# Opening of an eight-core graph network: x loaded twice by halves on two queues, the weights of most heads behind the first scores

**Profile.** One profiled execution on the slowest core, in us unless ns is written; L12 is line 12 of the kernel. 1 busy time (PEld: TensorE's weight loads), 2 busy tenths in 40 slices (PEclk: granted clock), 3 DMA queues, 4 the chain that ended last, 5 costly groups with the idle time before them and its releaser, 6 DMA issues. The chain is left out here.

```text
span 396.9 us, 7598 instructions; the slowest of 8 cores (394.7 to 396.9 us)
## 1 busy us (share of the span) xinstructions
PE 360.5 (91%) x2959; PEld 232.0 (58%) x2959; DVE 280.4 (71%) x449; ACT 227.9 (57%) x442; POOL 185.3 (47%) x106
## 2 busy tenths in 40 slices
PE   4768999999999999999998897887999998999792
PEld 3435766666666767576676664576343443655681
DVE  2298978998889988899898216954314895326775
ACT  2257776877786877868687553883210202016983
POOL 1076646464645645565655004630692466900410
PEclk9999999999999999999999999999899999999898
DMA  6930000000000000001000000000900000000001
GB/s 154 327 63 13 4 26 2 29 2 0 29 2 13 17 1 29 2 2 27 2 29 2 2 0 0 2 2 2 159 0 0 2 0 0 2 2 1 2 2 27
DMA packets 16341, 9.70 MB, mean 24 GB/s; under 512 B 13242, under 2 KB 14386, under 8 KB 16306
## 3 DMA queue, kind: packets, MB, share of 16 engines
q1 hardware_dynamic: 16306, 9.22, 9.3%
HBM read 8.92 MB, written 0.29 MB: 23 GB/s over the span
## 5 line engine op out<-in xcount | busy, mean ns | idle before, releaser
L787 POOL TENSOR_SCALAR st_floor_l<-st_tiles 128x1024 bf16<-128x1024 f32 x36 | 130.7, 3629 | 118.0 <-DVE st_tiles L547 118.0
L682 ACT ACTIVATE st_tiles<-st_tiles,st_neg_max 128x1024 f32<-128x1024 f32 x72 | 82.8, 1150 | 51.4 <-DVE st_neg_max L560 51.4
L547 DVE TENSOR_TENSOR st_tiles<-st_S,graph 128x1024 f32<-128x1024 f32 x72 | 85.4, 1219 | 23.6 <-PE st_S L388 23.4
L398 PEld LDWEIGHTS st_turn<-ident,st_tiles 128*128 128x128 f32 x576 | 61.3, 140 | 39.2 <-ACT st_tiles L682 36.5
L398 PE MATMUL st_turn<-ident,st_tiles 128*128 128x128 f32 x576 | 75.1, 280 | 9.2 <-ACT st_tiles L682 7.2
L689 ACT ACTIVATE turned<-st_turn 128x512 f32<-128x512 f32 x144 | 74.1, 598 | 6.8 <-PE st_turn L398 6.8
L388 PE MATMUL st_S<-st_keys,st_queries 64*128 64x512 f32 x256 | 63.6, 615 | 2.8 <-DVE st_tiles L547 2.8
L430 PEld LDWEIGHTS st_mix<-turned,x_cur 128*64 128x64 f32 x1024 | 55.9, 137 | 14.0 <-ACT turned L689 9.3
L430 PE MATMUL st_mix<-turned,x_cur 128*64 128x128 f32 x1024 | 62.6, 275 | 0.0
L560 DVE CUSTOM_DVE_ANT_0 st_tiles<-st_tiles,st_floor_e 128x1024 f32<-128x1024 f32 x36 | 43.9, 1220 | 0.1
L560 DVE CUSTOM_DVE_ANT_0 st_tiles<-st_tiles,st_floor_l 128x1024 f32<-128x1024 f32 x36 | 43.8, 1217 | 0.0
(11 more groups left out here) (223 smaller groups left out, 405.1 us busy)
## 6 DMA issues: line engine op xcount, KB each, us to landing
graph<-in_adj SPq DMA_DIRECT2D x8, 512.0 KB, 11.2
st_scale<-row_scratch SPq DMA_DIRECT2D x14, 128.0 KB, 2.9
la_w<-in_L_gnn_weight SPq DMA_DIRECT2D x4, 256.0 KB, 5.6
head_w<-in_L_gnn_Wh SPq DMA_DIRECT2D x2, 256.0 KB, 6.1
turned<-in_L_gnn_weight SPq DMA_DIRECT2D x2, 256.0 KB, 5.6
x_cur<-in_x SPq DMA_DIRECT2D x2, 128.0 KB, 4.9
st_out_w<-in_L_gnn_W_out SPq DMA_DIRECT2D x1, 256.0 KB, 12.6
out<-x_cur SPq DMA_DIRECT2D x4, 64.0 KB, 1.7
```

What stands on the lines that cost most here:

```text
L398: last = pe.transpose(bank[:, at(0, j, P)], tiles[:, t % RING, at(0, g * TPH + j, P)], k["ident"][:, :])
L547: dve.tensor_tensor(tiles[:, t % RING, :], S[:, side, :], k["graph"][:, i, :], ALU.mult).then_inc(taken[side], 1)
L682: act.activation(tiles[:, t % RING, :], tiles[:, t % RING, :], ACT.Exp, bias=neg_max[:, u % 4, i:i + 1], scale=-1.0, accum_out=row_sum[:, ...
L787: pool.tensor_scalar(floor_l[:, p % 2, :], tiles[:, late(p) % RING, :], 0.0, NEG_HEADS, ALU.is_equal, ALU.mult).then_inc(floor_l_in, 1)
```

**Timings so far.**

| | before |
|---|---|
| time, median of 3 (lowest, highest) | 400.44 us (400.37, 427.14) |
| the profiled execution, its own time | 398.69 us |
| its span on the slowest core | 396.9 us |
| PE, DVE, ACT, POOL busy | 91%, 71%, 57%, 47% |
| PE, DVE busy in 16 to 20 us | 1.83, 2.45 of 4 us |
| PE, DVE busy in 25 to 30 us | 3.88, 4.99 of 5 us |
| PE, DVE busy in 40 to 50 us | 10.00, 9.76 of 10 us |
| turning x, eight transposes (9.25 us in) | 1.97 us |
| the gram products of heads 0 to 4, ten matmuls with a wait (5.71 us in) | 2.39 us |
| mean granted TensorE clock, dies 0 and 1 | 0.984, 0.986 |
| read from HBM | 8.92 MB |

**Reference program.**

```python
def gat_layer(x, graph, W, b):
    h = x @ W
    s = jnp.einsum('bnd,bmd->bnm', h, h) * graph
    s = jnp.where(s == 0.0, NEG_INF, s)
    a = jax.nn.softmax(s, axis=2)
    return jnp.einsum('bnm,bmd->bnd', a, h) + b
heads = jax.vmap(lambda W, b: gat_layer(flow_x, graph, W, b))(Wh, bh)   # 8 heads, Wh (8, 64, 128)
x = _layernorm(x + _L0_gnn_ref(x, adj, ...), axis=-1)                   # x (8, 1024, 64), adj (1024, 1024)
x = _layernorm(x + _L1_gnn_ref(x, adj, ...), axis=-1)
x = _layernorm(x + _L2_gnn_ref(x, adj, ...), axis=-1)
x = _layernorm(x + _L3_gnn_ref(x, adj, ...), axis=-1)
```

**Change tried.** x goes straight into `paired`, each half of the nodes in two copies, one issued by SyncE and one by ScalarE. Behind it SyncE loads the weights of heads 0 and 1 and four graph tiles, ScalarE the weights of heads 2 to 7; the table load of ScalarE follows in the same block. The second copy of the weights and x in its own layout come after the other graph tiles. There are two gram groups instead of three; the second is turned and multiplied behind the first score, and ScalarE takes its results. VectorE takes the first half of the turned x. The eight transposes of the identity ahead of the query are gone.

```diff
+FIRST_TILES = (TPH, 0, 1, TPH + 1)
...
@@ -73,13 +76,22 @@
         cleared, ident_made, dup_made = sem("cleared"), sem("ident_made"), sem("dup_made")
         block = local.enter_context(nc.Block())
 
+        xv, gv = x.rearrange("(t p) c -> p t c", p=P), adj.rearrange("(t p) m -> p t m", p=P)
+
         @block.sync
         def _(sync):
-            sync.dma_start(head_w[at(0, 0, C)], Wh.rearrange("h c d -> c h d")).then_inc(w_in[0], 16)
             for half in range(2):
-                sync.dma_start(x_cur.rearrange("p (t h) c -> p t h c", h=2)[:, :, half, :],
-                               x[at(0, half, HALF)].rearrange("(t p) c -> p t c", p=P)).then_inc(x_in, 16)
-            sync.dma_start(head_w[at(0, 1, C)], Wh.rearrange("h c d -> c h d")).then_inc(w_in[1], 16)
+                sync.dma_start(paired[:, at(0, half, TPH), 0, :], xv[:, at(0, half, TPH)]).then_inc(x_in[half], 16)
+            sync.dma_start(head_w[at(0, 0, C), 0:2, :], Wh[0:2].rearrange("h c d -> c h d")).then_inc(w_in[0], 16)
+            for t in FIRST_TILES:
+                sync.dma_start(k["graph"][:, t, :], gv[:, t]).then_inc(graph_in[t], 16)
+
+        @block.scalar
+        def _(act):
+            for half in range(2):
+                act.dma_start(paired[:, at(0, half, TPH), 1, :], xv[:, at(0, half, TPH)]).then_inc(x_in[half], 16)
+            act.dma_start(head_w[at(0, 0, C), 2:HEADS, :], Wh[2:HEADS].rearrange("h c d -> c h d")).then_inc(w_in[2], 16)
+            act.preload_act_table_set("natural_log_exp_and_others")
 
         @block.gpsimd
         def _(pool):
...
@@ -120,7 +132,7 @@
     END = BASE[-1] + 2 * STEPS_IN + 1
     RING = 5
 
-    GROUPS = [(0, 2), (2, 5), (5, HEADS)]
+    GROUPS = [(0, 2), (2, HEADS)]
 
     def group_of(h):
         return next(g for g, (first, end) in enumerate(GROUPS) if first <= h < end)
@@ -261,15 +273,13 @@
 
         mixed, scale = sb("mixed", [P, HALF]), sb("scale", [P, HALF])
 
-        parts = sb("parts", [P, N])
+        parts = paired.rearrange("p t a c -> p (t a c)")
         inv_parts, pick_at = sb("inv_parts", [P, 2, NT], F32R), sb("pick_at", [2 * NT, TPH, 2])
         inv_t, pick = sb("inv_t", [2 * NT, P], F32R), sb("pick", [2 * NT, TPH, P], F32R)
         inv_rows = sb("inv_rows", [NT, 2, P])
 
-        paired = parts.rearrange("p (t a c) -> p t a c", a=2, c=C)
         values = scale.rearrange("p (t c) -> p t c", c=C)
         rest_in = sem("rest_in")
-        graph_in = [sem(f"graph_in{t}") for t in range(NT)]
         w_turned, w_taken, grams_mm, grams_in = sem("w_turned"), sem("w_taken"), sem("grams_mm"), sem("grams_in")
         turn_full = [sem(f"turn_full{n}") for n in range(3)]
         turn_free = [sem(f"turn_free{n}") for n in range(3)]
@@ -280,11 +290,11 @@
         inv_in, inv_split, pick_in = sem("inv_in"), sem("inv_split"), sem("pick_in")
         rows_stored, scale_in = sem("rows_stored"), sem("scale_in")
         y_biased, y_leaky = sem("y_biased"), sem("y_leaky")
-        paired_in = sem("paired_in")
+        x_cur_in = sem("x_cur_in")
         block = local.enter_context(nc.Block())
 
-        w_banks = [S[:, 0, 0:HALF], S[:, 0, HALF:N], S[:, 1, 0:HALF]]
-        gram_banks = [S[:, 1, HALF:N], S[:, 0, 0:HALF], mix[:, :]]
+        w_banks = [S[:, 0, 0:HALF], mix[:, :]]
+        gram_banks = [S[:, 1, HALF:N], mix[:, :]]
         wt = weights_t[:, 1, 0, :].rearrange("p (h d) -> p h d", h=HEADS)
         gv = adj.rearrange("(t p) m -> p t m", p=P)
         graph_order = [tile_of(t)[1] for p in range(STEPS_IN) for t in (late(p), early(p))]
@@ -306,10 +316,23 @@
             engine.wait_ge(turn_full[bank], use)
             return turn[:, bank, :], turn_free[bank]
 
+        def turned_weights(g):
+            first, end = GROUPS[g]
+            return w_banks[g][:, 0:(end - first) * C].rearrange("p (h c) -> p h c", c=C).unsqueeze(2).broadcast_to([P, end - first, 2, C])
+
+        def gram_products(g):
+            first, end = GROUPS[g]
+            return gram_banks[g][:, 0:(end - first) * C].rearrange("p (h c) -> p h c", c=C)
+
         @block.sync
         def _(sync):
             for t in graph_order:
-                sync.dma_start(k["graph"][:, t, :], gv[:, t]).then_inc(graph_in[t], 16)
+                if t not in FIRST_TILES:
+                    sync.dma_start(k["graph"][:, t, :], gv[:, t]).then_inc(graph_in[t], 16)
+            for half in range(2):
+                sync.dma_start(x_cur.rearrange("p (t h) c -> p t h c", h=2)[:, :, half, :],
+                               x[at(0, half, HALF)].rearrange("(t p) c -> p t c", p=P)).then_inc(x_cur_in, 16)
+            sync.dma_start(head_w[at(0, 1, C)], Wh.rearrange("h c d -> c h d")).then_inc(w_in[1], 16)
             sync.dma_start(head_b[:, :], bh.rearrange("h d -> d h"), allow_slow_non_contiguous=True).then_inc(rest_in, 16)
             sync.dma_start(out_w[:, :, :], W_out.rearrange("(h d) o -> d h o", d=HID)).then_inc(rest_in, 16)
             sync.dma_start(bias[:, :], b_out.unsqueeze(0).broadcast_to([P, C])).then_inc(rest_in, 16)
@@ -339,7 +362,7 @@
             def query(u):
                 places = [bank_for("query", u, half) for half in range(2)]
                 if kind(u) == HEAD:
-                    pe.wait_ge(grams_in, group_of(head_of(u) + 1) + 1)
+                    pe.wait_ge(grams_in, 1 if u == 0 else len(GROUPS))
                     for half in range(2):
                         wait_taken(pe, "x_t", 0, half)
                     for n, (bank, full) in enumerate(places):
@@ -353,14 +376,19 @@
                     for half, (bank, full) in enumerate(places):
                         pe.matmul(bank, k[f"dup{half}"][:, :], sums[:, :], start=True, stop=True).then_inc(full, 1)
 
-            def turn_x(u):
-                for half in range(2):
-                    pe.wait_ge(paired_in, half + 1)
-                    bank, full = bank_for("x_t", u, half)
-                    for t in range(TPH):
-                        last = pe.transpose(bank[:, at(0, t, P)], paired[:, half * TPH + t].rearrange("p a c -> p (a c)"),
-                                            k["ident"][:, :])
-                    last.then_inc(full, 1)
+            def turn_x_half(half):
+                pe.wait_ge(x_in[half], 32)
+                bank, full = bank_for("x_t", 0, half)
+                for t in range(TPH):
+                    last = pe.transpose(bank[:, at(0, t, P)], paired[:, half * TPH + t].rearrange("p a c -> p (a c)"),
+                                        k["ident"][:, :])
+                last.then_inc(full, 1)
+
+            def turn_w(g):
+                first, end = GROUPS[g]
+                for h in range(first, end):
+                    last = pe.transpose(w_banks[g][:, at(0, h - first, C)], head_w[0:C, h, :], k["ident"][0:C, 0:C])
+                last.then_inc(w_turned, 1)
 
             def turn_sums(u):
                 bank, full = bank_for("values", u, 0)
@@ -419,6 +447,7 @@
 
                     if u == 0:
                         pe.wait_ge(grams_in, len(GROUPS))
+                        pe.wait_ge(x_cur_in, 32)
                     wait_count(pe, mixed_in, u)
                     if kind(u) == OUTPUT:
                         wait_taken(pe, "values", u, 0)
@@ -492,20 +521,17 @@
                 for _ in range(count):
                     pe.transpose(mix[:, 0:P], k["ident"][:, :], k["ident"][:, :])
 
+            turn_x_half(0)
             pe.wait_ge(w_in[0], 16)
-            for g, (first, end) in enumerate(GROUPS):
-                for h in range(first, end):
-                    last = pe.transpose(w_banks[g][:, at(0, h - first, C)], head_w[0:C, h, :], k["ident"][0:C, 0:C])
-                last.then_inc(w_turned, 1)
+            turn_w(0)
+            turn_x_half(1)
             grams(0)
+            query(0)
+            score(0)
+            pe.wait_ge(w_in[2], 16)
+            turn_w(1)
             grams(1)
-            turn_x(0)
-            keep_warm(8)
-            query(0)
-            grams(2)
-
-            pe.wait_ge(grams_in, 2)
-            score(0)
+
             for time in range(END):
                 for t in turned_tiles(time):
                     turn_tile(t)
@@ -628,24 +654,12 @@
                 dve.wait_ge(y_leaky, q + 1)
                 dve.tensor_tensor(x_cur[:, own, :], x_cur[:, own, :], place, ALU.add)
 
-            def take_turned_w(g):
-                dve.wait_ge(w_turned, g + 1)
-                first, end = GROUPS[g]
-                turned_w = w_banks[g][:, 0:(end - first) * C].rearrange("p (h c) -> p h c", c=C)
-                dve.tensor_copy(wt[:, first:end, :].rearrange("p h (a c) -> p h a c", a=2),
-                                turned_w.unsqueeze(2).broadcast_to([P, end - first, 2, C])).then_inc(w_taken, 1)
-
-            def take_grams(g):
-                dve.wait_ge(grams_mm, g + 1)
-                first, end = GROUPS[g]
-                grams = gram_banks[g][:, 0:(end - first) * C].rearrange("p (h c) -> p h c", c=C)
```

(46 more changed lines are left out.)

**Forecast.** The prediction took a serial opening chain, then nearly full VectorE and TensorE, to set the time. Of some 4 us gained at the first score, 1.5 us allowed back left about 2.4: 398.0 us, between 396.0 and 400.6.

**After the run.** Change in run time: +1.3%.

The changed kernel took 404.6 us (median of 4, 403.49 to 405.57), the kernel before, with one more run beside it, 400.81 us (median of 4). The ratio is 1.0129, with a 95% interval of 1.01 to 1.0157. One of those four runs of the kernel before took 427.14 us, in a slower state of the chip, and stands outside the ratio; against 400.44 us, the median of the other three, the changed kernel's median alone would give 1.0104, near the low end of the interval.

What follows compares the result with a forecast made beforehand.

Steps and rivals of the forecast that it cites:

- the opening alone is touched: Before the stream of tiles has work: the change acts only on the serial chain up to VectorE's first product at 17.86 us.
- its shift reaches the end about whole: After the first product VectorE and TensorE are nearly full, so about 2.4 of some 4 us should remain at the end.
- the first score would start near 11.9 us instead of 15.84: Opening chain: two heads' weights near 7 us, then turns and grams 2.1, query 2.0, a copy 0.7.
- the estimates of the loading: Loads at the start, by two queues: first half of x at 4.7 us, second near 6.5, two heads' weights near 7.
- the way to the other side: SyncE's four graph issues, near 1 us each, hold the first transpose to about 7 us; slower end of about 401.5 us.
- removing the eight warming transposes shortens the chain: Ahead of the first query: the eight transposes leave the chain, along with the pairing (1.15 us) and last gram group (1.14 us).
- 1.5 us cover the slow first score and the six heads' work: Around the first two scores: 1.5 us allowed as given back for both, from a gain of some 4 us.
- the prediction's own prices: First score at lower clock 4.0 us instead of 1.99; six heads' turns and grams about 3 us where 2.5 are free.
- The way to a slower end: First block ends only after SyncE's four graph issues; whole opening at the lower clock, six heads' work behind it: about 401.5 us.

**Why the prediction was wrong.**

The main cause of the measured loss of 1.29% is that TensorE ran the first query and the first score at the lower of its two clock levels, on three of eight cores without a break through the second score too, because the eight transposes of the identity that kept it busy ahead of the first query were gone. With those eight put back and nothing else changed, the ratio to the kernel before fell from 1.0129 to 1.0032, three quarters of the loss; the kernel before, with nothing but those eight taken out, became slower by 0.61% (0.39 to 0.82%). The second cause is that the first block of the program now ends behind SyncE's issue of four graph tiles: with these issues moved into the second block the ratio was 1.0065. With both undone it was 1.0015 (0.9994 to 1.0035), no difference that these runs can tell, so what is left of the change, the earlier loading, shows no gain either.

- **That the opening alone is touched, and that its shift reaches the end about whole.** Right up to the last mixing of the eighth head: from the first mixing to that one each core took 192.3 to 192.5 us in every kernel. Behind it the cores scatter by some 4 us.
- **That the first score would start near 11.9 us instead of 15.84, a gain of some 4 us.** This step failed: in the changed kernel the first score started at 12.13 to 15.36 us, in the mean of the cores at 13.6 us, just as before. First, 15.84 us was read from the slowest core, whose x came late (ScalarE could take it at 8.57 us, on the other seven at 6.49 to 7.45 us); those seven cores of the kernel before started their first score at 12.84 to 14.21 us. Only 0.9 to 2.3 us were to be had there, and the core with the latest opening was slowest by just 0.1 us. Second, the x that lands early isn't turned early: the first transpose came at 5.7 to 9.0 us by core, on each 0.40 to 0.45 us behind SyncE's last issue of the first block. With the graph issues out of that block the transpose came at 4.2 to 4.7 us, where the prediction had put x at 4.7, and the first score started at 11.7 to 12.5 us, where it had 11.9. So the estimates of the loading were sound, and the wait for the block was the term left out. The prediction named this wait, but as the way to the other side, not in its sum.
- **That removing the eight warming transposes shortens the chain.** It does, but by less than it costs. From the first transpose of x to the query the kernel before without them saved 0.45 to 0.92 us by core, since they partly filled a wait for ScalarE's copy of the turned x (0.78 us on core 2 without them); put back into the changed kernel they cost 1.2 us there. Against that stand the slow query and first score: 0.90 and 1.8 us more on most cores. The prediction took the late core's query of 1.98 us as proof that the clock was low anyway; on six of eight cores it took 1.09 to 1.11 us, and the first score behind it 1.99 us on all.
- **That 1.5 us cover the slow first score and the six heads' work.** Too small: the prediction's own prices, 2.0 us for the score and about 0.5 us for that work, add up to 2.5 us, and on the slowest core both together cost 3.55 us. There the first score took 1.79 us more than before, and the second score started 4.26 us instead of 2.5 us behind the first product, 1.76 us more. The query's 0.90 us come on top, which the prediction counted as slow before and after. The 1.76 us are mostly clock too: with warming put back the second score started 2.7 us behind the first product on all cores. Moving the six heads' work behind the second score gained nothing (1.0132).
- **The way to a slower end.** The block's end and the low clock behind it were the two mechanisms that did act, with 401.5 us as their price; the kernel took 404.6 us, so that price was too low. What was missed is that the slowest of eight cores counts, and that the change spread them: the first mixing came at 35.2 to 39.4 us, against 34.1 to 35.4. Two things make the spread, the block's end and how long the lower level lasted: the core that turned x first (5.72 us) stayed slow through the second score, the one that turned it last (8.95 us) didn't, and both came to the first mixing at 37.1 to 37.3 us; the two cores at 39.4 us were late (8.0 us) and slow. The kernel before without its warming had the same mean as the changed one, 37.0 us, but all cores within 0.7 us, and lost half as much.

Where the earlier loading went: into the wait for the block's end; with that removed, into the wait for two heads' weights (TensorE stands still for 0.8 to 1.7 us, until 6.4 to 7.1 us) and into the slow query and score behind it. The Trainium skill, "DMA: Bandwidth & Descriptors", section "Issuing engines are not separate DMA queues", says that transfers started by different engines interleave on the same 16 DMA engines. No run here isolates this. On core 2 of the changed kernel the copies of x issued by ScalarE took 3.8 and 5.0 us to land, those of SyncE, issued at the same time, 2.6 and 3.4 us, so each half of x was whole only with the slower of its copies.

The Trainium skill, "TensorE: Matmul & The Clock Gate", section "What's actually happening", puts the rule on the clock so: "the default state is throttled, and activity releases the throttle". The runs agree: with the eight transposes the first score took 1.99 us on all cores, without them 3.3 to 3.8 us, in both kernels.

What stays open: how far the two causes overlap, which rests on one trace of each kernel, and what lengthened the stretch from the first mixing to the end by 0.7 us in the mean after the change (362.2 against 361.5 us). Single cores of all kernels scatter there by 4 us, and the scatter goes with the granted clock: the eleven cores whose mean was 0.979 or lower took 363.0 us in the mean, the eighteen at 0.987 or above 361.3 us. Why a core got the lower value isn't shown.

**What to carry to other kernels.**

Dummy work ahead of a latency-bound chain isn't overhead until its own cost and the clock behind it are both measured: here eight transposes of 1.5 to 1.9 us lengthened the chain by 0.5 to 1.2 us, and without them the next two groups of matmuls took nearly twice as long (1.99 instead of 1.09 us, 3.8 instead of 1.99 us). Before counting on an earlier load, see what else the consumer waits for: here TensorE started only when SyncE had issued the last load of the first block, and four issues held SyncE 5.1 us on the slowest core. Where the slowest of eight cores is the time, read a chain on all of them, since the slowest core's opening can be an exception.

**What the runs showed of the hardware that was not expected.**

- **Issue time differs from core to core and from one issue to the next.** Four issues of 512 KB each took SyncE from 2.75 to 6.02 us on the eight cores, with single ones on core 2 between 0.43 and 2.18 us. On every core the first transpose came 0.40 to 0.45 us behind the last of them, so this spread the first transposes over 3.2 us. What makes an issue long isn't shown.
- **A clock won early was lost early.** In the kernel before, on the six cores with a query of 1.09 to 1.11 us the second score took 3.30 to 3.68 us, at a granted clock of 0.50; on the one core with a slow query (1.98 us) it took 1.99 us. The same split was seen with both causes undone (two cores against six) and with the warming alone put back (query of 1.10 to 1.37 us and second score of 3.2 to 3.5 us on three cores, 1.69 us or more and 1.99 us on five). In the kernel before TensorE stood still for 2.5 us between the two scores on all eight cores, the core that kept the clock among them, so this gap alone doesn't decide it; what does isn't shown. The fast query saves 0.9 us, the slow second score costs 1.3 to 1.7 us.
- **A printed clock of 1.00 didn't exclude the lower level.** At the start of an execution the granted clock read 1.00 while the eight matmuls of a score took 3.78 us; a slow score behind a fast one read 0.50.
